# Scan stage with another order of steps within a slot, and tiles centred by multiply-and-add

### Which function is being tuned?

```python
# scan block, with h = layernorm(x)
ms = mean(h * h);  xr = h * rsqrt(ms + 1e-4) * norm_w
u = einsum('bsd,nd->bsn', xr, W_in) + b_in           # 1024 -> 256
state = decay * state + u_t                           # along the sequence
y = einsum('bsn,dn->bsd', states, W_out) + b_out + einsum('bsd,ed->bse', xr, W_skip) + b_skip
x = x + layernorm(h + y)
# FFN: bit_linear(layernorm(x), w1) -> depthwise conv -> silu -> bit_linear(.., w2), layernorm, residual
#   weight: clip(round(w / mean|w|), -1, 1);  activation: round(x * 127 / max|x|) by token
# attention over the heads of one token, with bit_linear projections; then a low-rank FFN
```

### Which lines change?

In the scan, PE goes turn, outer, skip instead of skip, outer, turn. DVE settles weight pieces at the end of the slot instead of the start, and scans a window one slot later. ACT reads the pieces at the start of the slot, then rescales, normalises (tile n+6 instead of n+5) and stores; its project is split, with the bias step at the start of slot 3 of a window and the copies of the states at its end. SP fetches tile n+8 in slot n, which waits for the store of tile n-4 (before: n+9, which waited for that of n-3). Ahead of the FFN and the attention, POOL centres a tile as x * -1 + mean instead of x - mean, and the scale that follows is negated by one more small instruction.

```diff
@@ scan_sync
-        if 3 <= n < NT + 3 and n + 9 < NT:
-            fetch(n + 9)
+        if n >= 4 and n + 8 < NT:
+            fetch(n + 8)
@@ scan_scalar
     def project(k):
         for i in range(2):
             E.activation(m.us[k % 2][:, i, :], m.psU[i][:], AF.Identity,
                          bias=m.b_in[:, i:i + 1])._wait_ge(s.a_up, 2 * k + i + 1).then_inc(s.a_u, 1)
-            if k >= 2:
-                E.wait_ge(s.y_mm, 4 * (k - 2) + 4)
+
+    def states(k):
+        if k >= 2:
+            E.wait_ge(s.y_mm, 4 * (k - 2) + 4)
+        for i in range(2):
             E.copy(m.sbf[k % 2][:, i, :], m.ss[k % 2][:, i, :])._wait_ge(
                 s.a_scan, 2 * k + i + 1).then_inc(s.a_sb, 1)
     project(0)
+    states(0)
     norm(4)
+    norm(5)
     for n in range(NT + 4):
-        if n + 5 < NT:
-            norm(n + 5)
-        if 1 <= n <= NT:
-            rescale(n - 1)
-        if 3 <= n < NT + 3:
-            put(n - 3)
+        if n + 1 < NT and n % 4 == 3:
+            project(n // 4 + 1)
         for c in scan_steps(n):
             if c < len(W_SCAN.steps):
                 read_piece(E, m, s, W_SCAN, m.a_ring, m.a_scr, m.f_acc, m.f_rs, F_MEAN, c)
-        if n + 2 < NT and n % 4 == 2:
-            project(n // 4 + 1)
+        if 1 <= n <= NT:
+            rescale(n - 1)
+        if n + 6 < NT:
+            norm(n + 6)
+        if 3 <= n < NT + 3:
+            put(n - 3)
+        if n + 1 < NT and n % 4 == 3:
+            states(n // 4 + 1)
@@ scan_vector
-        for c in scan_steps(n):
-            if c >= W_SCAN.lag:
-                settle_piece(E, m, s, W_SCAN, m.a_ring, w1_piece(m), c - W_SCAN.lag)
         if n + 6 < NT:
             stats(n + 6)
         if n + 5 < NT:
             take(n + 5)
         if n < NT:
             join(n)
-        if n + 2 < NT and n % 4 == 2:
+        if n + 1 < NT and n % 4 == 3:
             project(n // 4 + 1)
+        for c in scan_steps(n):
+            if c >= W_SCAN.lag:
+                settle_piece(E, m, s, W_SCAN, m.a_ring, w1_piece(m), c - W_SCAN.lag)
@@ scan_tensor
+        if n + 5 < NT:
+            turn(n + 5)
+        if n < NT:
+            outer(n)
         if n + 1 < NT:
             skip(n + 1)
-        if n < NT:
-            outer(n)
-        if n + 5 < NT:
-            turn(n + 5)
@@ measure_gpsimd (FFN; quant_gpsimd of the attention likewise)
-        E.tensor_scalar(x[:], x[:], mv[:, t, 0:1], None, ALU.subtract)._wait_ge(
+        E.tensor_scalar(x[:], x[:], -1.0, mv[:, t, 0:1], ALU.mult, ALU.add)._wait_ge(
             s.q_mean, n + 1).then_inc(s.q_cen, 1)
...
-        E.tensor_tensor(iv, rc, rs, ALU.mult)._wait_ge(*own.last()).then_inc(s.q_scale, 1)
+        E.tensor_tensor(iv, rc, rs, ALU.mult)._wait_ge(*own.last()).then_inc(*own.step())
+        E.tensor_scalar(iv, iv, -1.0, None, ALU.mult)._wait_ge(*own.last()).then_inc(s.q_scale, 1)
```

More of the change, by code:

```diff
@@ L1468, in quant_gpsimd @@
         t = min(i - 1, 3)
-        E.tensor_scalar(xw[:, t, :], xw[:, t, :], mv[:, t, 0:1], None, ALU.subtract)._wait_ge(
+        E.tensor_scalar(xw[:, t, :], xw[:, t, :], -1.0, mv[:, t, 0:1], ALU.mult, ALU.add)._wait_ge(
             s.q_mean, NT + 4 * k + t + 1).then_inc(s.q_cen, 1)
@@ L1483, in quant_gpsimd @@
         E.tensor_tensor(iv, rc, rsc, ALU.mult)._wait_ge(*own.last()).then_inc(*own.step())
+        E.tensor_scalar(iv, iv, -1.0, None, ALU.mult)._wait_ge(*own.last()).then_inc(*own.step())
         E.tensor_scalar(av, a7, m.t_mwc[:, 2:3], None, ALU.mult)
```

### What does the profiler show before the change?

One profiled execution on the slowest core, in us unless ns is written; L12 is line 12 of the kernel. 1 busy time (PEld: TensorE's weight loads), 2 busy tenths in 40 slices (PEclk: granted clock), 3 DMA queues, 4 the chain that ended last, 5 costly groups with the idle time before them and its releaser, 6 DMA issues.

```text
span 2549.9 us, 37518 instructions; the slowest of 8 cores (2529.0 to 2549.9 us)
## 1 busy us (share of the span) xinstructions
PE 2103.6 (82%) x11460; PEld 1004.5 (39%) x11460; DVE 1852.0 (73%) x3177; ACT 1612.3 (63%) x2462; POOL 1196.5 (47%) x1431
## 2 busy tenths in 40 slices
PE   1767754679999999999998569999995688889985
PEld 1333322334444444444443235555553243334442
DVE  2556666999999999999896637888875446665543
ACT  1565654766566665656795538777886376666564
POOL 4444554045747575666555722322301445555444
PEclk9989886999999999999999779999996799998887
DMA  7587875512111111110466534655465822322111
GB/s 234 167 277 255 262 233 168 175 33 67 42 58 51 50 59 58 60 41 34 137 210 206 206 66 88 132 118 106 81 147 123 162 82 72 106 90 74 66 42 75
DMA packets 155725, 300.51 MB, mean 118 GB/s; under 512 B 77534, under 2 KB 83678, under 8 KB 155532
## 3 DMA queue, kind: packets, MB, share of 16 engines
q1 hardware_dynamic: 142136, 269.78, 35.8%
q10 hardware_dynamic: 7412, 23.09, 2.4%
q0 software_dynamic: 5984, 5.24, 1.5%
HBM read 227.29 MB, written 75.50 MB: 119 GB/s over the span
## 4 chain that ended last, share of the span: by engine, by line
PE 44%; DVE 28%; issue 9%; POOL 7%; ACT 7%; DMA 4%; ACTq 1%; SPq 0%; DVEq 0%; POOLq 0%
PE c_psH L1272 10%; PE c_psO L1306 9%; PE b_psP L1787 6%; PE f_psO L2211 3%; DVE c_cv L1143 3%; PE b_psP L1795 2%; PE f_psH L2230 2%; DVE c_mnb L1157 2%; PE f_psQ L2243 2%; DMA a_stout<-c_w1t 2%; PE a_psY L733 2%; DVE c_cv L1145 1%; DVE c_mxb L1156 1%; DVE c_w L470 1%; DVE c_h2b L1179 1%
## 5 line engine op out<-in xcount | busy, mean ns | idle before, releaser
L1272 PE MATMUL c_psH<-c_xqT,c_w 128*128 128x512 bf16 x2048 | 494.8, 386 | 56.8 <-DVE c_cv L1145 55.4
L1272 PEld LDWEIGHTS c_psH<-c_xqT,c_w 128*128 128x128 fp8e4 x2048 | 196.7, 99 | 305.1 <-issue 93.0
L1047 ACT ACTIVATE c_cv<-c_psH,c_cw 128x512 f32<-128x512 f32 x256 | 175.2, 685 | 199.4 <-PE c_psH L1272 199.0
L1306 PE MATMUL c_psO<-c_w,c_h2b 128*128 128x512 fp8e4 x1024 | 245.5, 387 | 18.3 <-DVE c_h2b L1179 16.0
L2043 ACT ACTIVATE f_hs<-f_psH,f_b 128x512 bf16<-128x512 f32 x256 | 168.4, 685 | 128.1 <-PE f_psH L2230 128.0
L1306 PE MATMUL c_psO<-c_w,c_h2a 128*128 128x512 fp8e4 x1024 | 244.0, 382 | 0.0
L1787 PE MATMUL b_psP<-b_xqT,c_w 128*128 128x512 bf16 x1024 | 232.9, 380 | 1.5 <-DVE b_xqT L1686 0.9
L1642 ACT ACTIVATE b_pr<-b_psS,b_nb,b_scl 128x128 bf16<-128x128 f32 x512 | 192.7, 470 | 65.3 <-DVE b_nb L1706 64.8
L1143 DVE SCALAR_TENSOR_TENSOR c_cv<-c_psH,c_cw,c_cv 128x510 f32<-128x510 f32 x256 | 188.9, 738 | 51.5 <-ACT c_cv L1047 50.0
L1469 POOL TENSOR_SCALAR c_h2a<-c_h2a,b_mv 128x1024 f32<-128x1024 f32 x32 | 91.5, 2861 | 228.9 <-DVE b_mv L1457 228.9
L1145 DVE SCALAR_TENSOR_TENSOR c_cv<-c_psH,c_cw,c_cv 128x510 f32<-128x510 f32 x256 | 191.6, 748 | 9.1
(11 more groups left out here) (299 smaller groups left out, 4511.6 us busy)
## 6 DMA issues: line engine op xcount, KB each, us to landing
c_xs<-x SPq DMA_DIRECT2D x52, 512.0 KB, 4.3
c_xr<-x SPq DMA_DIRECT2D x32, 512.0 KB, 4.0
c_h2b<-c_w2t SPq DMA_DIRECT2D x32, 512.0 KB, 4.5
x<-c_xr SPq DMA_DIRECT2D x32, 512.0 KB, 2.6
c_h2a<-x SPq DMA_DIRECT2D x8, 2048.0 KB, 11.0
b_ctx<-b_cx SPq DMA_DIRECT2D x32, 512.0 KB, 4.0
c_h2a<-b_ctx SPq DMA_DIRECT2D x32, 512.0 KB, 5.5
a_xs<-x SPq DMA_DIRECT2D x24, 512.0 KB, 5.0
```

Source lines behind the costliest of these rows:

```text
L1272: ins = E.matmul(h[:], m.w1[:, c, 128 * i:128 * (i + 1)], m.cxqT[k % 2][:, c, :], start=(c == 0), stop=(c == 7))
L1306: ins = E.matmul(o[:, 512 * half:512 * (half + 1)], m.h2[k % 2][:, c, 128 * t:128 * (t + 1)], m.w2[:, c, 512 * half:512 * (half + 1)], sta ...
```

### How fast was the old version?

| | us or share |
|---|---|
| time, median of 3 runs (lowest to highest) | 2545.95 (2545.18 to 2546.99) |
| the profiled execution's own time | 2551.48 |
| its span on the slowest core (core 5) | 2549.9 |
| busy over the span: PE, DVE, ACT, POOL | 82%, 73%, 63%, 47% |
| 100 to 200 us: PE, DVE, ACT, POOL busy; DMA share; moved | 70.7, 55.4, 62.1, 47.0 us; 0.81; 260 GB/s |
| 200 to 300 us: PE, DVE, ACT, POOL busy; DMA share; moved | 72.9, 64.8, 60.6, 52.7 us; 0.73; 248 GB/s |
| 600 to 700 us (FFN): PE, DVE, ACT, POOL busy | 96.8, 93.1, 61.2, 64.2 us |

### What was expected?

The scan, about 300 of 2546 us, was taken as bound by rings of waits, its first dozen slots by loads. 12 us from later slots plus centring's 1 or 2 made 13 less: 2533 us, 2500 to 2554 for 8 in 10.

### Faster or slower?

Run time went down by 1.2%.

The changed kernel took 2513.48 and 2522.31 us beside 2545.18 to 2553.03 us before. The ratio is 0.9883, with a 95% interval of 0.9841 to 0.9924: about 30 us faster (0.9883 x 2546.47 = 2516.7), inside the forecast range of 2500 to 2554 and further from 2546 than the 2533 forecast. In its other executions, the profiled one (2547.52 us) included, the cores of at least one die ran at a lower granted clock than they else do; these executions are left out of the ratio, and the trace is read on cores 0 to 3, which had 0.937 to 0.940 as before.

The account below looks back on a forecast made before the run.

Parts of the forecast that it names:

- the scan's slot is a ring of waits: Scan slot before: join, POOL's small steps, ACT's rescale and rounding, DVE's settle, stats, take, next join; 9.6 us join to join.
- outer ahead of skip opens it: PE in the scan: outer no longer stands behind skip, which waits 4.22 us for join; join runs under skip's matmuls.
- the DMA's ring of store, fetch and load: Scan: store 7.0 us, then fetch, loads 7.8 us, about 5 us ACT work; some 20 us for two slots, unchanged.
- the scan's later slots: The 20 scan slots after the first dozen: about 0.6 us saved each, 12 us together.
- the slots that were put at nothing: The first dozen scan slots, which wait for loads: no saving expected.
- join no longer behind settle: DVE in the scan: join stood behind settle, which waits 3.46 us for ACT's rounding; freeing it was counted among the cuts.
- The way to slower that the prediction named: Settle at slot's end frees weight buffers later: ring about 21.5 us for two slots, 0.5 us more in 20 slots, 2556 us.
- The reads ahead of the rescale: ACT in the scan: rounding of weight pieces no longer stands behind the rescale, one of the ring's cuts; no separate size.
- The centring: POOL, 2.87 us a tile; four tiles at the FFN's start may give 1 or 2 us if quicker; later hidden.

### Why was the prediction right, and where its sum was off?

The measured ratio is 0.9883: faster, inside the range, 30 us where 13 were forecast. The main cause is the new order of the scan: with it and the old centring the kernel took 2509 to 2514 us (ratio 0.9850), the whole gain. It cuts three rings of waits in a slot, each cut worth little while another ring stands. In a slot PE does two products of a tile (skip and outer), DVE sums them with the input (join), ACT rescales the sum and issues the store. (1) TensorE now does outer ahead of skip, so the join of a tile no longer waits for the skip product of the next one: with TensorE's old order put back the kernel took 2526 to 2538 us (ratio 0.9924, 19 us worse). (2) The window's projection moved a slot later on ACT and DVE, so DVE's scan no longer waits for ACT's bias step: with the projection put back to its old slot it took 2541 and 2542 us, nearly the time before, and that wait came to 41.9 us on core 0. (3) ACT's store no longer stands behind a rescale that waits for the join: 19 of the first 30 stores on core 0 went out right behind such a rescale before, 13 with (1) and (2) alone, none after. Given to the kernel before, (1) alone made 0.9982 (5 us), (2) alone 2547 us in one execution (nothing), both 0.9912 (22 us). The worth of (3) is concluded and not shown: the changed kernel with its settle of weight pieces put back to the start of the slot, where the kernel with (1) and (2) has it too, made 0.9820, 23 us better, and neither the centring nor the place of the rescale, each put back by itself, cost anything. The store alone, without the fetch that waits for it, was not moved.

- That the scan's slot is a ring of waits and that outer ahead of skip opens it was right. With TensorE's old order in an otherwise changed kernel a chain is join, skip, outer, turn (the transposes), join in 7.55 us, with nothing else in it. This ring is not the whole of a slot: the first twelve took 10.1 us each before (120.8 / 12).
- The step that failed first: the DMA's ring of store, fetch and load was put at some 20 us for two slots (transfers of 7.0 and 7.8 us, and about 5 us of ACT work), which the order would leave as it was; that is what two of the first slots took (20.1 us), so they were to save nothing. The first twelve saved 25 us. The 5 us of ACT work are not in the ring: in the changed kernel the store goes out 0.2 us after the last read has begun, and store, fetch and load run at 16.1 us for two slots in the chain of core 0; the twelve slots have 15.9 in the mean. In the kernel before the transfers were in the chain for 30 of 95 us on core 0 and 43 to 45 on cores 1 to 3. So those slots did wait for loads in part, as the prediction said, but join and skip, a store behind a join, and the window's projection stood in between, and these the order took out.
- That the measured time lies in the range is in part luck: the gain was forecast for the scan's later slots, and more than half of the scan's gain came from the slots that were put at nothing.
- The later slots were forecast at 0.6 us each, 12 in 20 slots. They saved 17.6 us in 19 (179.4 to 161.8 us from join 12 to join 31), 0.9 each: faster there was right, the size was short, and one of the cuts that it rested on was no gain.
- The second step that failed: join no longer behind settle (DVE's clip of a weight piece, which frees its buffer) was counted as a gain. Settle put back to the start of the slot gave 2502 us (ratio 0.9820), faster than the new order with settle at the end (0.9850). The way to slower that the prediction named is there: settle at the slot's end, load, reads, rescale, norm, turn, join and settle are the chain of the later slots, at 18.0 us for two slots rather than the 21.5 estimated. The kernel before took 18.9 us for two of these slots (179.4 / 19 each), so the ring bounds the gain instead of turning it.
- The reads ahead of the rescale were counted as a cut. With the rescale put back ahead of the reads, the kernel took 2508 to 2514 us (0.9852): the cut is worth nothing once the join comes early.
- The centring was put at 1 or 2 us at the FFN's start and hidden later. One tile went from 2.87 to 1.12 us; the passage from the last join to the FFN's first matmul is 33.7 us before and 33.9 after, and 37.4 with the old centring in the new order. So it repays what the order costs there, and the total shows none of it.
- Not foreseen: 9 of the 41 us went again, 2 in the FFN, 2 in the attention and 5 in the last stage. The cause is open, and the size may be of that one trace: with the new order and the old centring 44 us were saved by the last join and 40 at the end of the span.
- Not weighed either: TensorE's granted clock over 75 to 335 us of core 0 was 0.89 before and 0.92 after, and a matmul took 213 and 201 ns in the mean. Whether that only follows from fewer waits or is a cause of its own, no run separates.

### What carries over to other kernels?

When engines meet once a slot, list every ring that closes through in-order neighbours (what stands ahead of it on its engine), not only the one the chain shows: here single cuts gave 5 and 0 us, two together 22, the whole change 30 and its order with the old centring 38. A store's place in an engine's order is to be weighed like a compute step's, for the fetch into its buffer and the loads behind that fetch wait with it. A step that frees a buffer belongs as early in the slot as its input allows: moving it behind the join cost some 8 us (0.9820 against 0.9850, each known to 0.0015 to 0.0020) of what the other moves had gained.

### What did the runs show that was not expected?

POOL's pass over 1024 float32 a partition took 2.87 us as a subtraction of one scalar column and 1.12 us as x * -1 + mean: two operations were quicker than one. In the attention, over 32 tiles as in the FFN, it was 2.91 and 1.17 us (core 0).

A store can be issued ahead of ACT's own work that precedes it in the program. The timeline of ACT on core 0 after (start, us, engine, line):

```profile
163.31 1.06 ACT L453 ACTIVATE a_scr<-a_wst 128x1024 bf16<-128x1024 f32 x1 [0.37 <-DMA a_wst<-c_w2t]
163.53 0.33 ACTq L586 DMA_DIRECT2D x<-c_xs  x1
...
164.37 1.22 ACT L581 ACTIVATE a_tt<-a_tt,a_po 128x1024 f32<-128x1024 f32 x1
165.50 1.23 ACT L564 ACTIVATE a_xr<-a_xs,a_pv 128x1024 bf16<-128x1024 f32 x1
```

The program has the three reads (L453), rescale (L581), norm (L564) and then the store (L586). The store went out at 163.53, while the read of 163.31 was running, 0.8 us before the rescale began and 2 us before the norm. The Trainium skill, "Advanced Engine Details and Errata", section "Sequencer Loop", says that an engine instruction, once read, is pushed into a queue and waits for its semaphores and resources; the trace agrees in so far as the store passed two activations that had not begun, by up to 2 us. A wait ahead of the store held it back all the same: in the kernel before the store of 115.45 went out 0.05 us after the rescale that had waited for POOL's small steps had begun. So here a store stood behind the waits ahead of it in the program, not behind the work.
